# First attention in float32r halves on 64-row tiles, with a ring of three PSUM banks and paired value matmuls

**Profiler page.** One profiled execution on the slowest core, in us unless ns is written; L12 is line 12 of the kernel. 1 busy time (PEld: TensorE's weight loads), 2 busy tenths in 40 slices (PEclk: granted clock), 3 DMA queues, 4 the chain that ended last, 5 costly groups with the idle time before them and its releaser, 6 DMA issues.

```text
span 3082.1 us, 50524 instructions
## 1 busy us (share of the span) xinstructions
PE 2950.7 (96%) x15142; PEld 1374.3 (45%) x15142; DVE 1918.7 (62%) x2320; ACT 1798.3 (58%) x3311; POOL 569.4 (18%) x645
## 2 busy tenths in 40 slices
PE   5999999999999999999999995899999999999998
PEld 1333333333333333333333323466666666666666
DVE  6777777777777777777777741344444444445444
ACT  1677777677777777777767771444444444444442
POOL 3211221220220221122122000211111111111110
PEclk9999999999999999999999996999999999999999
DMA  1122112112112112211211200000000000000000
GB/s 45 37 51 61 47 47 67 45 40 72 42 49 64 50 49 54 64 49 40 67 45 40 67 21 23 14 14 14 14 14 14 14 14 14 19 22 14 14 7 14
DMA packets 76082, 111.98 MB, mean 36 GB/s; under 512 B 34056, under 2 KB 35080, under 8 KB 76040
## 3 DMA queue, kind: packets, MB, share of 16 engines
q1 hardware_dynamic: 76040, 111.44, 13.2%
HBM read 34.25 MB, written 17.33 MB: 17 GB/s over the span
## 4 chain that ended last, share of the span: by engine, by line
PE 89%; ACT 4%; issue 2%; DVE 2%; DMA 1%; SPq 1%; POOL 1%; ACTq 0%; POOLq 0%; DVEq 0%
PE banks L1083 16%; PE banks L1095 16%; PE banks L1072 12%; PE banks L1227 7%; PE banks L1215 7%; PE banks L1238 4%; PE banks L1174 4%; PE banks L1169 4%; PE banks L1201 2%; PE banks L1185 2%; PE banks L1015 2%; PE banks L1159 2%; ACT probs L709 1%; PE banks L1026 1%; PE banks L1038 1%
## 5 line engine op out<-in xcount | busy, mean ns | idle before, releaser
L869 DVE TENSOR_REDUCE neg_max<-banks 128x1 f32<-128x1024 f32 x1024 | 1212.2, 1218 | 427.4 <-PE banks L1072 424.6
L709 ACT ACTIVATE probs<-banks 128x512 f32<-128x512 f32 x2048 | 1145.3, 597 | 488.6 <-PE banks L1083 481.7
L1083 PE MATMUL banks<-qs,ks 98*128 98x512 bf16 x2048 | 700.4, 386 | 12.3 <-ACT probs L709 10.3
L1072 PE MATMUL banks<-ks,qs 96*128 96x512 bf16 x2048 | 541.6, 386 | 13.7 <-DMA ks<-parts 9.7
L1095 PE MATMUL banks<-probs,v_ones 128*32 128x512 f32 x4096 | 548.6, 608 | 0.0
L1083 PEld LDWEIGHTS banks<-qs,ks 98*128 98x128 bf16 x2048 | 181.5, 98 | 646.3 <-ACT probs L709 532.6
L1072 PEld LDWEIGHTS banks<-ks,qs 96*128 96x128 bf16 x2048 | 197.1, 98 | 286.3 <-issue 47.2
L1215 PE MATMUL banks<-qk 128*128 128x512 f32 x512 | 258.2, 596 | 21.7 <-DVE x L945 19.0
L1227 PE MATMUL banks<-probs,v_new 128*128 128x512 f32 x512 | 261.5, 603 | 0.0
L962 DVE TENSOR_REDUCE neg_max<-banks 128x1 f32<-128x1024 f32 x128 | 156.7, 1224 | 158.2 <-PE banks L1215 158.2
L760 ACT ACTIVATE qk<-banks,qkv_b 128x512 f32<-128x512 f32 x64 | 44.0, 687 | 263.1 <-PE banks L1201 263.1
(11 more groups left out here) (178 smaller groups left out, 3148.7 us busy)
## 6 DMA issues: line engine op xcount, KB each, us to landing
qs<-parts SPq DMA_DIRECT2D x384, 64.0 KB, 2.3
ks<-parts SPq DMA_DIRECT2D x384, 64.0 KB, 2.2
x_in<-in_x SPq DMA_DIRECT2D x16, 512.0 KB, 3.3
heads_out<-pv SPq DMA_DIRECT2D x256, 32.0 KB
x_res<-in_x SPq DMA_DIRECT2D x16, 512.0 KB, 3.2
inv<-inv_dram SPq DMA_DIRECT2D x16, 512.0 KB
xc_dram<-xc SPq DMA_DIRECT2D x16, 512.0 KB, 2.6
x_in<-xc_dram SPq DMA_DIRECT2D x16, 512.0 KB, 3.4
```

Source lines behind the costliest of these rows:

```text
L709: nc.scalar.activation(probs[:, g % RING, q, :], banks[:, 4 + k, :], ACT.Exp, scale=SCALE0).then_inc(s_exp, 1)
L869: nc.vector.tensor_reduce(neg_max[:, h % 2, c:c + 1], banks[:, 2 * (t % 2):2 * (t % 2) + 2, :].rearrange("n a m -> n (a m)"), AX_X, ALU.ma ...
L1072: ins = nc.tensor.matmul(banks[:, 2 * (t % 2) + k, :], qs[0:KROWS, h, c * P:(c + 1) * P], ks[0:KROWS, h, k * HALF:(k + 1) * HALF], start=T ...
L1083: nc.tensor.matmul(banks[:, 4 + k, :], ks[0:KROWS + 2, h, c * P:(c + 1) * P], qs[0:KROWS + 2, h, k * HALF:(k + 1) * HALF], start=True, sto ...
```

**Timings so far.**

- time, median of 3: 3086.04 us (3082.35 to 3089.12)
- profiled execution: span: 3082.1 us
- TensorE matmul busy: 2950.7 us (96%)
- VectorE busy: 1918.7 us (62%)
- ScalarE busy: 1798.3 us (58%)
- GpSimd busy: 569.4 us (18%)
- mean granted TensorE clock: 0.988

**Reference program.**

```python
# L0: layer norm over channels, attention with 8 heads of 16 channels, projection, residual
x_norm = _layernorm(x_flat, ln_g, ln_b)
qkv = x_norm @ qkv_w.T
q, k, v = ...                                    # (B, 8 heads, 1024, 16)
attn = softmax(jnp.einsum('bhnd,bhmd->bhnm', q, k) * scale)
out = jnp.einsum('bhnm,bhmd->bhnd', attn, v)
out = out.transpose(0, 2, 1, 3).reshape(B, N, Cc) @ proj_w.T + proj_b + x_flat
# L1: whitening by groups of 16 channels: covariance, inverse root by 10 Newton-Schulz steps, y = w @ decorr @ xc + b
# L2: group norm, attention with one head of 128 channels, projection, residual
# L3: upsample, leaky ReLU and downsample by a 12-tap separable filter
```

**Patch.**

- q and k are split in two float32r halves in place of three bf16 parts; three products (hi x hi, hi x lo, lo x hi) lie over 48 rows. Two heads share a tile: the even one begins at row 0, the odd one at row 64. A row half alternates from step to step, and scores and logits of one step are in opposite halves (they are 23 steps apart).
- TensorE's order in a step was logit half 0, then on even steps the scores of two steps, then values, then logit half 1. It becomes logit half 0, score half 0, logit half 1, score half 1.
- The value matmuls of two chunks come together every fourth step.
- Logit halves and jobs share a ring of three banks (4 to 6); the values' sum moves to bank 7. A waiting matmul asks for the reader of the item three before it. VectorE and ScalarE move a job's result ahead of the maxima or exponential of the step, not behind it.
- The two rows with the maximum are transposed once per pair of heads, in float32 (four jobs per element, eight before). The squares of the layer norm and the centered copy `xc` go from ScalarE to GpSimd. One fold of the covariance becomes a VectorE reduction. Jobs stand at other steps.
- Some tiles of the second stage get memory of their own, as the stacks are half as large.

```diff
-SPLIT = 6
+SPLIT = 3
+Q_SLOTS = (0, 0, 1)
+K_SLOTS = (0, 1, 0)
 KROWS = SPLIT * HD
+ROWS = 64
-LAG = 22
-PV_LAG = 5
+LAG = 23
+PV_LAG = 3
-SHIFT_STEPS = (-12, -4, 6, 12, 20, 28, 37, 44)
+SHIFT_STEPS = [2 * NCH * (p + 1) - LAG + 1 for p in range(NPAIR)]
+def ring_bank(i, item):
...
+    return 4 + (before + ring_items(i).index(item)) % 3
-        parts = sb("parts", [P, 2, 3, N], BF16)
+        parts = sb("parts", [P, 2, 2, N], F32R)
-        qs = sb("qs", [P, HEADS, N], BF16)
-        ks = sb("ks", [P, HEADS, N], BF16)
+        qs = sb("qs", [P, NPAIR, N], F32R)
+        ks = sb("ks", [P, NPAIR, N], F32R)
+                    for t, name in ((0, "q1"), (1, "k1")):
+                        f, hi, lo = qk[:, t, :], parts[:, t, 0, :], parts[:, t, 1, :]
...
+                        nc.gpsimd.tensor_scalar(hi, f, 1.0, 0.0, ALU.mult, ALU.add).then_inc(s_prep, 1)
...
+                        nc.gpsimd.tensor_tensor(lo, f, hi.bitcast(F32), ALU.subtract).then_inc(s_split, 1)
+            def free_bank(i, item):
+
+                now = ring_items(i)
+                at = now.index(item) - 3
...
+            def score(t, k, b):
+
+                p, c, r = t // (2 * NCH), t % (2 * NCH) // 2, ROWS * (t % 2)
+                if t % (2 * NCH) == 0 and k == 0:
+                    pe.wait_ge(s_stack[p], 4 * SPLIT * 16 * (b + 1))
+                if k == 0 and not (isinstance(b, int) and b == 0 and t < 2):
                     pe.wait_ge(s_max, STEPS * b + t - 1)
+                ins = nc.tensor.matmul(banks[:, 2 * (t % 2) + k, :], qs[r:r + KROWS, p, c * P:(c + 1) * P],
+                                       ks[r:r + KROWS, p, k * HALF:(k + 1) * HALF], start=True, stop=True)
+                if k:
+                    ins.then_inc(s_score, 1)
+
+            def logits(u, k, i):
+
+                p, c, r = u // (2 * NCH), u % (2 * NCH) // 2, ROWS * (u % 2)
+                if c == 0 and k == 0 and u % 2 == 0:
+                    pe.wait_ge(s_row[p % 2], 2 * 16 * (NPAIR // 2 * i + p // 2 + 1))
+                bank = free_bank(i, 2 * u + k)
+                nc.tensor.matmul(bank, ks[r:r + KROWS + 2, p, c * P:(c + 1) * P],
+                                 qs[r:r + KROWS + 2, p, k * HALF:(k + 1) * HALF], start=True, stop=True).then_inc(s_logit, 1)
                 for u in range(STEPS):
-                    if this:
-                        logits(u, 0, i)
-
-                    for t in range(u + LAG, u + LAG + 2) if u % 2 == 0 else ():
+                    t = u + LAG
+                    for k in range(2):
+
+                        if this:
+                            logits(u, k, i)
                         if t < STEPS and this:
-                            scores(t, i)
+                            score(t, k, i)
                         if t >= STEPS and nxt:
-                            scores(t - STEPS, i + 1)
-                    if u % 2 and u < PV_LAG and last:
-                        values(CHUNKS + (u - PV_LAG) // 2, i - 1)
-                    if u % 2 and u >= PV_LAG and this:
-                        values((u - PV_LAG) // 2, i)
-                    if this:
-                        logits(u, 1, i)
+                            score(t - STEPS, k, i + 1)
+                    if u == 1 and last:
+                        values(CHUNKS - 2, i - 1)
+                        values(CHUNKS - 1, i - 1)
+                    if u % 4 == 1 and u > 1 and this:
+                        values((u - 5) // 2, i)
+                        values((u - 5) // 2 + 1, i)
                     for name in jobs_at(i, u):
                         job(i, name)
```

More of the change, by code:

```diff
@@ L15 @@
 F32 = mybir.dt.float32
-BF16 = mybir.dt.bfloat16
+F32R = mybir.dt.float32r
 ALU = mybir.AluOpType
@@ L48, with kind_of @@
 CHUNKS = NPAIR * NCH
-Q_SLOTS = (0, 0, 1, 1, 0, 2)
-K_SLOTS = (0, 1, 0, 1, 2, 0)
-SHIFT_STEPS = (-12, -4, 6, 12, 20, 28, 37, 44)
-def shift_step(h):
-    return SHIFT_STEPS[h]
-JOBS_A = sorted(
[L68 to L72, removed]
+SHIFT_STEPS = [2 * NCH * (p + 1) - LAG + 1 for p in range(NPAIR)]
+JOBS_A = sorted(
+    [(2, "center0", "next"), (4, "center1", "next"), (8, "var", "next"), (12, "rstd0", "next"), (14, "rstd1", "next"),
+     (18, "q0", "next"), (20, "q1", "next"), (22, "k0", "next"), (24, "k1", "next"), (28, "v0", "next"), (30, "v1", "next"),
+     (32, "proj0", "last"), (34, "proj1", "last"), (36, "mean", "last"), (44, "turn0", "last"), (46, "turn1", "last"),
+     (50, "gram", "last"), (54, "fold", "last")]
+    + [(at % STEPS, f"shift{p}", "this" if at >= 0 else "next") for p, at in enumerate(SHIFT_STEPS)])
+BY_ACT = ("center", "q", "k", "v", "turn", "shift")
+def kind_of(name):
+    return name.rstrip("0123456789")
 def step_a(name):
@@ L82, in jobs_a, with act_jobs, dve_jobs, ring_items @@
     return [(u, name) for u, name, when in JOBS_A if on[when]]
-def moved_a(this, nxt, last):
-    return [(u, name) for u, name in jobs_a(this, nxt, last) if not name.startswith("shift")]
+def act_jobs(this, nxt, last):
+    return [(u, name) for u, name in jobs_a(this, nxt, last) if kind_of(name) in BY_ACT]
+def dve_jobs(this, nxt, last):
+    return [(u, name) for u, name in jobs_a(this, nxt, last) if kind_of(name) not in BY_ACT]
+def ring_items(i):
+    items = []
+    for u in range(STEPS):
+        if roles(i)[0]:
+            items += [2 * u, 2 * u + 1]
+        items += [n for at, n in jobs_a(*roles(i)) if at == u]
+    return items
 SLOTS = 4 * NCH
@@ L125, in jobs_before @@
     return i * n[2] + (n[0] + n[1] - n[2])
+def ring_bank(i, item):
+    n = [len(ring_items(k)) for k in (-1, 0, 1)]
+    assert n[2] % 3 == 0
+    if isinstance(i, int) and i < 1:
+        before = [0, n[0]][i + 1]
+    else:
+        before = n[0] + n[1]
+    return 4 + (before + ring_items(i).index(item)) % 3
 def over_elements(eng, iteration):
@@ L232, in build @@
         neg_mean = sb("neg_mean", [P, 1])
-        xc = sb("xc", [P, N])
-        xc_t = sb("xc_t", [P, NCH, P])
+        centered = sb("centered", [P, 2, N])
+        xc, xc_t = centered[:, 0, :], centered[:, 1, :].rearrange("n (k c) -> n k c", c=P)
         gram = sb("gram", [P, P])
@@ L385, in moved_before_b @@
                     eng.wait_ge(s_bmoved[k], jobs_before(i, jobs_b, 2) - but)
-        job_bank = banks[:, 7, :]
-        pv_bank = banks[:, 6, :]
+        pv_bank = banks[:, 7, :]
         def half(t, k):
@@ L422, in load_stack, with load_row @@
                     for s, part in enumerate(slots):
[L423 to L429, removed]
+                        for j in range(2):
+                            sp.dma_start(dst[ROWS * j + s * HD:ROWS * j + (s + 1) * HD, p, :].bitcast(F32),
+                                         parts[(2 * p + j) * HD:(2 * p + j + 1) * HD, t, part, :].bitcast(F32)).then_inc(s_stack[p], 16)
+            def load_row(i, p):
+                b = i if SHIFT_STEPS[p] >= 0 else i + 1
+                moved(sp, i, f"shift{p}")
+                sp.sem_inc(s_passed, 1)
                 if not (isinstance(b, int) and b == 0):
-                    sp.wait_ge(s_logit, 2 * STEPS * (b - 1) + 4 * NCH * (h // 2 + 1))
-                sp.dma_start(qs[KROWS:KROWS + 2, h, :], shift_t[:, h % 2, :]).then_inc(s_row[h % 2], 16)
+                    sp.wait_ge(s_logit, 2 * STEPS * (b - 1) + 4 * NCH * (p + 1))
+                for j in range(2):
+                    sp.dma_start(qs[ROWS * j + KROWS:ROWS * j + KROWS + 2, p, :].bitcast(F32),
+                                 shift_t[2 * NCH * j:2 * NCH * (j + 1), p % 2, :].bitcast(F32)).then_inc(s_row[p % 2], 16)
             def spread_pv(p, b):
@@ L491, in iteration @@
                             load_stack(p, i + 1)
[L492 to L497, removed]
+                    for p, at in enumerate(SHIFT_STEPS):
+                        if u == at % STEPS + 1 and (this if at >= 0 else nxt):
+                            load_row(i, p)
             over_elements(sp, iteration)
@@ L572, in iteration @@
                     b = i + 1
-                    pool.wait_ge(s_moved, moved_no(i, "var"))
+                    for k in range(2):
+                        moved(pool, i, f"center{k}")
+                        pool.sem_inc(s_passed, 1)
+                        nc.gpsimd.tensor_tensor(half(sq, k), half(xm, k), half(xm, k), ALU.mult).then_inc(s_sq, 1)
+                    moved(pool, i, "var")
                     nc.gpsimd.tensor_tensor(rstd8[:, :], var8[:, :], minus_half[:, :], ALU.pow).then_inc(s_prep, 1)
@@ L589, in iteration @@
                         for p in range(NPAIR):
[L590 to L595, removed]
-                        nc.gpsimd.tensor_scalar(hi, f, 1.0, 0.0, ALU.mult, ALU.add).then_inc(s_prep, 1)
[L597 to L604, removed]
+                            wait_alone(pool, s_stack[p], 4 * SPLIT * 16 * b)
+                    for t, name in ((0, "q1"), (1, "k1")):
+                        f, hi, lo = qk[:, t, :], parts[:, t, 0, :], parts[:, t, 1, :]
+                        moved(pool, i, name)
```

(110 more changed lines are left out.)

143 lines of the change are left out of this document (72 added, 71 removed).

**Predicted.** TensorE was taken to bound the first attention at about 111 us per element; its work would fall to 32 + 28 + 22 = 82, with stalls 95.5, so 15.4 x 16 = 246 us less: 2840 us, range 2740 to 2990.

**Effect.** The kernel now needs 0.55% more time.

The changed kernel takes 3099.16 us (median of 5, 3095.09 to 3106.52) against 3086.02 us before: ratio 1.0055, 95% interval 1.0039 to 1.0072. It is slower by half a per cent where 246 us less were forecast. The profiled execution has a span of 3097.3 us and a mean granted TensorE clock of 0.934 (0.988 before).

The account below looks back on a forecast made before the run.

Parts of the forecast that it names:

- the sum: First attention, per element: TensorE needs about 32 + 28 + 22 = 82 us; with stalls between three engines, 95.5 us.
- TensorE bounds before: Steady part of the first attention: TensorE busy 1188 of 1200 us, VectorE 892, ScalarE 868, so TensorE's stream sets the time.
- the second stage does not change: Second stage: unchanged, so the 246 us less come from the first attention's sixteen elements.
- A float32r matmul streams like the bf16 one: Score and logit matmuls: a float32r matmul of 512 columns streams as fast as the bf16 one, 0.22 us.
- row halves overlap: Score and logit tiles in rows 0-63 and 64-127, issued alternately: neighbours overlap, giving 28 us per element, not 56.
- The pairs cost 128 x 0.22 = 28 us: First attention: 128 score and logit pairs at 0.22 us cost TensorE 28 us per element, not 56.
- TensorE's whole work 82: First attention, per element: values 32, pairs 28, jobs and switches 22, about 82 us for TensorE.
- Three engines near 80 us stall each other: TensorE, VectorE and ScalarE, tied by two score buffers and three ring banks, stall with 2 us value blocks: 95.5 us per element.
- The clock stays: Not written in the prediction; its sum took every TensorE duration at full clock.
- a float32r matmul at half speed: Score and logit matmuls take twice the bf16 time without overlap: 56 us more per element, near 3950 us; slower overall 0.15.
- no overlap: Score and logit matmuls have bf16 speed but row halves do not overlap: about 3040 us; slower overall 0.15.

**Why the prediction was wrong.**

The prediction was 2840 us (2740 to 2990), faster with a chance of 0.82; measured were 3099.16 us, slower by 0.55%. The steady part did not gain: 111.1 us per element for 111.6 before and 95.5 forecast.

**Main cause.** TensorE's own stream got shorter by only half of what was forecast, and waits and a lower clock took that half back. With readers that take half of each tile (ScalarE 256 of 512 columns, VectorE 512 of 1024), so that TensorE hardly waits, an element takes 96.5 us: 15.1 less than the 111.6 before, where 29.6 less were forecast (82). The 14.6 us from there to the measured 111.1 are waits for ScalarE and VectorE and lost clock. Two single edits show what could be had back. With the value matmuls of one chunk every second step in place of two chunks in one block of 1.86 us, nothing else changed, the kernel took 2939.34 us, 8.5 us per element less, and the granted clock of the steady part was 0.98 for 0.93. With bf16 in place of float32r, order untouched, it took 2983.77 us, 6.0 us per element less; its weight load takes 94 ns for 189. With both it took 2814.99 us. That this lies 25 us from the forecast is luck: it is not the kernel that was forecast, and in it TensorE was busy for 91.2 us per element where the sum has 82, and 6 us were left for stalls where it has 13.5.

**TensorE bounds before, and the second stage does not change.** Right: TensorE was busy 1188 of 1200 us before, and from 1960 to 2800 us it is busy 822.9 us for 823.5 before.

**A float32r matmul streams like the bf16 one, and row halves overlap.** Right as to the stream. A pair, one score and one logit matmul in opposite row halves, takes 0.23 us behind another pair (0.21 in bf16). With both tiles in the same half four matmuls took 1.12 us in place of 0.66, and the whole kernel 3577.44 us. The Trainium skill, page "TensorE: Matmul & The Clock Gate", section "Part 3: Packing small matmuls — row/col tiling", says that small matmuls at different tile positions run concurrently in the array; the trace agrees, with 0.23 us for two.

**The pairs cost 128 x 0.22 = 28 us, TensorE's whole work 82.** This is the step that failed. With the readers taking half, an element took 96.5 us, and the score and logit matmuls kept TensorE busy for 48.0 us of it (597.21 us of 1200), 0.37 us a pair. The value matmuls took 31.8 us (394.7 of 1200) for 32 forecast, and the 16.7 us that remain for jobs, switches and idle time are fewer than the 22 forecast. The price of 0.22 us holds only behind another pair. Behind values or a job, which comes 38 times per element in the trace of the changed kernel, a pair takes 0.43 us, and behind a wait 0.50 us (0.32 and 0.39 in bf16, whose weight load takes half as long). 38 x 0.43 + 90 x 0.23 makes 37 us; the other 11 us lie with pairs that came behind a wait or were parted by one, and are not told apart further.

**Three engines near 80 us stall each other, 13.5 us in all.** The size came out near, 14.6 us, but in part by luck: the 14.6 us hold the lost clock, which the sum did not have, and the block of value matmuls was mentioned without setting its length against what the readers have in stock. With the block split, an element takes 8.5 us less. ScalarE waited for TensorE 199 times in 1200 us, for 1.6 us on average (longest 4.1); with single chunks 401 times for 0.73 (longest 2.1). Three logit banks hold at most three exponentials of about 0.53 us, which does not bridge 1.86 us. What ScalarE and VectorE lose there can come back as TensorE's wait: in one stretch of the changed kernel's trace it stood behind a maximum of 1.23 us. The Trainium skill, page "TensorEngine Tiling (Array Packing)", section "PSUM Bottleneck", warns that after a speedup by tiles the reading of PSUM may be the bottleneck. The trace agrees in part: with half the reading the kernel took 2852.56 us, yet VectorE and ScalarE were busy for only 73% and 67% of the steady part (873.89 and 801.02 of 1200 us), and splitting the value block brought 160 us with their reading unchanged.

**The clock stays.** This step wasn't written, but the sum took every duration at full clock. The granted clock was 0.93 in the steady part and 0.83 and 0.77 at its ends; a value block that straddled a drop took 3.28 us for 1.86. That the clock counts by itself, and is no mere sign of waits, is shown by adding work: with 20 more matmuls of 128 rows per element the clock was 0.99, the unchanged value matmuls took 31.5 us per element for 35.2, and the kernel took 3028.68 us, 70 us less. The clock's part is at most (1.00 - 0.93) x 1200 = 84 us in the 1200 us, 7.8 us per element. The Trainium skill, page "TensorE: Matmul & The Clock Gate", section "Terms", puts the penalty at half the time spent at half rate; that is the same product, here an upper bound because part of that time TensorE waited anyway.

**The other side.** The slower outcomes named were a float32r matmul at half speed (3950 us) and no overlap (3040 us). Neither happened. The terms of the sum, 32 + 56 + 22 = 110 us per element, would have put the second nearer 3070 us than 3040. No overlap, when made, cost far more, 3577 us, and the granted clock was 0.81 in its steady part.

How the 160 us of the grouping divide between clock and waits stays open: the clock's rise from 0.93 to 0.98 bounds its share at 60 of the 92 us that 1200 us of the steady part lose. Why the clock falls in the changed kernel is not shown either.

**What to carry to other kernels.**

When a change relieves the engine that bounds, lay out one period as a sequence before adding up: the longest stretch in which it feeds nobody (here 1.86 us of values) against the work that the readers have in their banks (here 3 x 0.53 us). If the stretch is longer, try splitting it, even if it means more switches (here 160 us less). Price a matmul by what stands in front of it (here 0.23 us behind its like, 0.43 behind another kind, 0.50 behind a wait), and look at the granted clock of the stretch after every change, as a sum of durations at full clock does not contain it.

**What was not expected of the hardware.**

- Extra matmuls by zero weights made the kernel faster: 3028.68 us for 3099.16, with the granted clock of the steady part at 0.99 for 0.93.
- The clock was lowest, 0.81 in the steady part, in the one run of the kernel whose score and logit tiles came one at a time in 48 to 50 rows of the same half, though TensorE's matmuls were busy for 1177 of 1200 us there and for 1165 in the changed kernel (0.93). Before, with one tile at a time in 96 to 98 rows, it was 1.00.
- A float32r weight load took 189 ns and a bf16 one 94 in otherwise equal kernels, while the streams of 512 columns took 0.23 and 0.21 us per pair.
